# One block for both phases, and values that stay in SBUF, in a fused patch-embedding, attention and masked-attention kernel

## What was changed

- Both phases are in one block; a function `first_ended` waits for the stores only on GpSimd, SyncE and VectorE, where they next use the space.
- `va` and `vta` hold the values of all pairs in SBUF; ScalarE copies a pair's values in two operations. `v_rows` is gone: its stores, its loads and the five copies of each pair. GpSimd copies each sample's values beside their ones in `vm`, in three copies.
- One pair's values are made at the end of the first phase, nine without a break but for the class steps, six within the second phase's first two steps (as before).
- `sim_parts` is laid out anew and loaded in two parts; the sum over heads is eight matmuls, and the class steps work on 64 partitions of 82 tokens.
- The stages of the first phase stand in another order on PE, ACT and DVE.

```diff
-def values_out(nc, act, va, vta, scratch, p, first, tails, done, before, stored):
-    j = p % 2
-    main = va[:, j, :, 0:17 * H].rearrange("p b (h c) -> p b h c", c=17)
-    nc.scalar.activation(main[:, :, :, 0:DH], first.rearrange("p (b h d) -> p b h d", b=2, h=H), ACT.Copy, scale=1 / UP).then_inc(done, 1)
-    for b in range(2):
-        ...
-        for e in range(2):
-            ...
-            nc.scalar.activation(dst[:, :, e, 0:DH], src[:, :, e, :], ACT.Copy, scale=1 / UP).then_inc(done, 1)
-    act.wait_ge(done, VOUT * (before + 1))
-    for i, t in enumerate((va, vta)):
-        act.dma_start(scratch["v"][2 * p:2 * p + 2, :, i * VP:i * VP + VP].rearrange("b p x -> p b x"), t[:, j, :, :]).then_inc(stored[j], 16)
+def values_out(nc, va, vta, p, first, tails, done):
+    nc.scalar.activation(va[:, 2 * p:2 * p + 2, :].rearrange("p b d -> p (b d)"), first, ACT.Copy, scale=1 / UP).then_inc(done, 1)
+    nc.scalar.activation(vta[0:PT, p, :], tails[0:PT, 0:D], ACT.Copy, scale=1 / UP).then_inc(done, 1)
...
     # first phase, SyncE
+            def load_sums(m):
+                sp.wait_ge(st_s[m], 64 * NPAIR // 2)
+                for i in range(2):
+                    sp.dma_start(sn[:, i, m * 2 * T:(m + 1) * 2 * T],
+                                 scratch["sim"][i, :, :, m * 2 * T:(m + 1) * 2 * T].rearrange("g h t -> (g h) t")).then_inc(ld_sn[m], 16)
...
-                for j in range(2):
-                    sp.wait_ge(st_q[j], 96 * NPAIR // 2)
...
+            load_sums(1)
     # first phase, the order on PE
-                (3, NPAIR, ptrans), (2, NPAIR, qproj), (1, NPAIR, t1), (3, NPAIR, context), (4, NPAIR, qcols),
-                (2, NPAIR, scores), (2, NPAIR, vproj), (LASTV, 1, first_values(0)), (4, NPAIR, kcols), (3, NPAIR, t2),
-                (4, NPAIR, simparts)] + [(LASTV, 1, first_values(p)) for p in range(1, VFIRST)], 0, *LOOP, NS, 2)
+                (3, NPAIR, ptrans), (2, NPAIR, qproj), (3, NPAIR, context), (4, NPAIR, qcols), (1, NPAIR, t1),
+                (2, NPAIR, scores), (LASTV, 1, first_values), (4, NPAIR, simparts), (4, NPAIR, kcols),
+                (2, NPAIR, vproj), (3, NPAIR, t2)], 0, *LOOP, NS, 2)
...
     # second phase, GpSimd
+            def values(n, k, half):
+                p, b = pair_of(n, half, k), k % 2
+                need(pool, s["pv_done"], 4 * (n - 3))
+                pool.wait_ge(va_ready, upto(2 * p + 2, 2 * NPAIR))
+                ...
+                pool.tensor_copy(main[:, :, 0:DH], va[:, bass.ds(n, 1), :].rearrange("p a (h d) -> p (a h) d", d=DH)).then_inc(s["vm_ready"], 1)
+                for e in range(2):
+                    ...
+                    pool.tensor_copy(dst[:, :, e, 0:DH], src[:, :, e, :]).then_inc(s["vm_ready"], 1)
     # second phase, PE
+            pe.wait_ge(s1["k_lo"], NPAIR)
+            meanwhile = {3 * VSUMS: similarity, 3 * VSUMS + 1: turned, 3 * VSUMS + 4: extremes, 3 * VSUMS + 5: spread_range}
+            for m in range(3, 3 * VEARLY):
+                if m in meanwhile:
+                    meanwhile[m]()
+                vproj(m // 3, m % 3)
     # second phase, ACT
+            load_xc(act, NXC)
+            act.wait_ge(ld_sn[1], 32)
+            nc.scalar.activation(sn[:, 0, 2 * T:4 * T], sn[:, 0, 2 * T:4 * T], ACT.Sqrt).then_inc(nrm_ready, 1)
+            for p in range(1, VEARLY):
+                v_evac(p)
```

More of the change, by code:

```diff
@@ L31 @@
 UP = 16.0
-VFIRST = 4
+NXC = 4
+HT = T // 2
 HALVES = ((0, 0), (0, 1), (1, 0))
@@ L136 @@
-VOUT = 5
-def first_phase(nc, keep, scratch, xt, txt, w_tok, b_tok, a_wqt, a_wkt, a_wv, f_wqkv, f_wqt, f_g, f_wp, f_bp, consts):
-    con, ident16, ident, h0, ht, wv2, wp, bp, va, vta = keep
+        va = sb("va", [P, B, D])
+        vta = sb("vta", [P, NPAIR, D])
+        xc = [sb(f"xc{j}", [P, 2 * KC, 2 * T], F16) for j in range(NXC)]
+        SIM_PLACE = B - 6
+        sn = va[:, SIM_PLACE:B, :].rearrange("p b d -> p (b d)")[:, 0:8 * T].rearrange("p (i t) -> p i t", i=2)
+        regs = sb("regs", [4 * H, 3, HT])
@@ new lines, in fusion_program, with sem @@
+        cls = sb("cls", [4 * H, 4, HT], F16)
+        ones2 = sb("ones2", [2, 4 * H])
+        ident = con[:, C_ID:C_ID + P]
+        keep = (con, ident16, ident, h0, ht, wv2, wp, bp, va, vta, xc, sn, regs, cls, ones2)
+        def sem(name):
+            return whole.enter_context(nc.semaphore(name))
+        with nc.Block() as block:
+            stored = first_phase(nc, block, sem, keep, scratch, xt, txt, w_tok, b_tok, a_wqt, a_wkt, a_wv, f_wqkv, f_wqt, f_g, f_wp, f_bp, consts)
+            second_phase(nc, block, stored, keep, scratch, consts16, out)
@@ new lines, in values_out, with first_phase @@
+def values_out(nc, va, vta, p, first, tails, done):
+    nc.scalar.activation(va[:, 2 * p:2 * p + 2, :].rearrange("p b d -> p (b d)"), first, ACT.Copy, scale=1 / UP).then_inc(done, 1)
+    nc.scalar.activation(vta[0:PT, p, :], tails[0:PT, 0:D], ACT.Copy, scale=1 / UP).then_inc(done, 1)
+def first_phase(nc, block, sem, keep, scratch, xt, txt, w_tok, b_tok, a_wqt, a_wkt, a_wv, f_wqkv, f_wqt, f_g, f_wp, f_bp, consts):
+    con, ident16, ident, h0, ht, wv2, wp, bp, va, vta, xc, sn, regs, cls, ones2 = keep
@@ L211, in first_phase @@
                  "sim_done sim_evac dve_turn pool_turn sp_turn").split()
-        s = {n: sem(n) for n in names}
+        s = {n: sem(f"first_{n}") for n in names}
         st_he = [sem(f"st_he{j}") for j in range(3)]
@@ L215, in first_phase @@
         st_k = [sem(f"st_k{j}") for j in range(2)]
-        ld_xc, first_v, first_va, padded = sem("ld_xc"), sem("first_v"), sem("first_va"), sem("padded")
-        st_v = [sem(f"st_first_v{j}") for j in range(2)]
+        ld_xc = [sem(f"ld_xc{j}") for j in range(NXC)]
+        ld_sn = [sem(f"ld_sn{j}") for j in range(2)]
+        v_out, va_ready, nrm_ready, class_step = (sem(m) for m in ("v_out", "va_ready", "nrm_ready", "class_step"))
         st_x = [sem(f"st_x{j}") for j in range(2)]
@@ L233, in by_dim, with load_xc @@
             return t.rearrange("p (m d s) -> p m s d", s=GH, d=DH)
+        def load_xc(eng, p):
+            eng.dma_start(xc[p % NXC][:, :, :], scratch["x2"][:, :, p * 2 * T:(p + 1) * 2 * T]).then_inc(ld_xc[p % NXC], 16)
         def transposed_parts():
@@ new lines, in _, with weights, rstd, emit @@
+        @block.gpsimd
+        def _(pool):
+            for i, (t, value) in enumerate(((ht[32:64, :, :], 0.0), (p2[:, P:P + PT], 0.0), (mx[96:P, :], 0.0),
+                                            (mv1[96:P, :, :], 0.0), (mv2[96:P, :, :], 0.0), (su[:, :], 1.0),
+                                            (mhalf[:, :], -0.5), (wg[:, :, :, :], 0.0),
+                                            (regs[:, 0, :], 0.0), (regs[:, 1, :], 1.0), (regs[:, 2, :], 0.0), (regs[0:32, 0, 0:REG], -MASKED),
+                                            (regs[0:32, 1, 0:REG], 0.0), (regs[0:32, 2, 0:REG], 1.0), (cls[:, :, :], 0.0), (ones2[:, :], 1.0))):
+                pool.memset(t, value).then_inc(s["cleared"], 1)
+                pool.wait_ge(s["cleared"], i + 1)
+            def weights(n, k, half):
+                pool.wait_ge(s["gss_ready"], 1)
+                pool.tensor_tensor(grn[:, :], gss[:, :], mhalf[:, 0:KC], ALU.pow).then_inc(s["grn_ready"], 1)
+                pool.wait_ge(s["grn_ready"], 1)
+            def rstd(mv, ve, rs, i):
+                def emit(n, k, half):
+                    pool.wait_ge(s[f"mv{i}_done"], (n + 1) * 3)
+                    pool.sem_inc(s["pool_turn"], 1)
+                    pool.tensor_scalar(ve[:, :], mv[:, :, 1], EPS, 1.0, ALU.add, ALU.mult).then_inc(s[f"ve{i}_done"], 1)
+                    pool.wait_ge(s[f"ve{i}_done"], n + 1)
+                    pool.tensor_tensor(rs[:, :], ve[:, :], mhalf[:, :], ALU.pow).then_inc(s[f"rs{i}_done"], 1)
+                    pool.wait_ge(s[f"rs{i}_done"], n + 1)
+                return emit
+            def register_copies(n, k, half):
+                pool.wait_ge(s["q_lo"], n + 1)
+                pool.sem_inc(s["pool_turn"], 1)
+                for i in range(2):
+                    t3 = qhl[k][:, i, :, :, :].rearrange("p c b t -> p (c b) t")
+                    pool.tensor_copy(t3[:, :, T:TQ], t3[:, :, 0:REG]).then_inc(s["q_dup"], 1)
+                    pool.wait_ge(s["q_dup"], 2 * n + i + 1)
+                    pool.sem_inc(s["pool_turn"], 1)
+            run_steps(pool, [(1, 1, weights), (1, NPAIR, rstd(mv1, ve1, rs1, 1)), (3, NPAIR, rstd(mv2, ve2, rs2, 2)), (4, NPAIR, register_copies)],
+                      0, 6, 16, NS, 2)
@@ L806, in second_phase @@
+    ended = [(m, 96 * NPAIR // 2) for m in st_q + st_k] + [(m, 64 * NPAIR // 2) for m in st_s] + [(m, 16 * NPAIR // 2) for m in st_x]
+    return s, ended, load_xc, ld_sn, ld_xc, v_out, va_ready, nrm_ready, class_step
+def second_phase(nc, block, first, keep, scratch, consts16, out):
+    con, ident16, ident, h0, ht, wv2, wp, bp, va, vta, xc, sn, regs, cls, ones2 = keep
```

(228 more changed lines are left out.)

1486 lines of the change are left out of this document (612 added, 874 removed).

## What the kernel has to compute

```python
h = concat([patchify(x) @ W.T + b, txt], axis=1)
e = layernorm(h)
h = h + softmax(causal((e @ W_Q) @ (e @ W_K).T / 16)) @ (e @ W_V)        # first phase
q, k, v = split_heads(layernorm(h) @ W_qkv)                              # 16 heads of 16
sim = (normalised(g) * normalised(q[:, 5:])).sum(-1).mean(-1)            # per token, over the heads
sim = (sim - sim.min()) / (sim.max() - sim.min())                        # extremes over ALL samples
pos = sim > 0.9
# a token attends to 5 registers and to the tokens of its own class; the registers take the mean over both classes
out = where(pos, attn(keys=registers + pos), attn(keys=registers + not pos))   # second phase
h = h + out @ W_proj + b_proj
```

## Baseline

| | |
|---|---|
| time, median of 3 runs (lowest to highest) | 685.36 us (685.17 to 688.64) |
| profiled execution: its own time | 681.94 us |
| its span in the profile | 680.1 us |
| PE busy | 583.2 us (86%) |
| DVE busy | 431.6 us (63%) |
| ACT busy | 342.0 us (50%) |
| POOL busy | 83.7 us (12%) |
| DMA | 84.98 MB, mean 125 GB/s |

### One profiled run, no edit

One profiled execution on the slowest core, in us unless ns is written; L12 is line 12 of the kernel. 1 busy time (PEld: TensorE's weight loads), 2 busy tenths in 40 slices (PEclk: granted clock), 3 DMA queues, 4 the chain that ended last, 5 costly groups with the idle time before them and its releaser, 6 DMA issues.

```text
span 680.1 us, 23558 instructions
## 1 busy us (share of the span) xinstructions
PE 583.2 (86%) x8385; PEld 409.0 (60%) x8385; DVE 431.6 (63%) x1155; ACT 342.0 (50%) x842; POOL 83.7 (12%) x157
## 2 busy tenths in 40 slices
PE   4786999999999998773784889998999999999996
PEld 3664777677676776452552566665666666666664
DVE  0358667888788865302532777787877777777742
ACT  0044446555564555143323656666666656566563
POOL 3111111212112210002001011001111111110010
PEclk9897999999999999796898699999999999999999
DMA  6730154565665757998998344343334333444211
GB/s 219 234 111 28 54 112 111 124 117 133 132 114 127 122 99 168 113 179 194 253 237 239 86 121 121 101 118 97 104 108 118 111 95 103 114 118 116 69 39 41
DMA packets 118008, 84.98 MB, mean 125 GB/s; under 512 B 67680, under 2 KB 105184, under 8 KB 117960
## 3 DMA queue, kind: packets, MB, share of 16 engines
q1 hardware_dynamic: 105032, 72.21, 46.0%
q10 hardware_dynamic: 12928, 12.13, 6.8%
HBM read 45.68 MB, written 39.13 MB: 125 GB/s over the span
## 4 chain that ended last, share of the span: by engine, by line
PE 33%; DVE 6%; issue 5%; DMA 5%; ACT 3%; ACTq 1%; DVEq 0%; SPq 0%
PE pO L1130 11%; PE pX L1039 7%; PE pB L1087 7%; DVE mx L1319 4%; DMA v_rows<-vta 4%; PE pX L1151 2%; PE pX L1167 2%; ACT os L1236 1%; PE pX L1158 1%; PE pA L1087 1%; ACT vta L130 1%; DMA em<-sim_parts 1%; DVE rd L1335 1%; ACT va L124 1%; ACTq L133 1%
## 5 line engine op out<-in xcount | busy, mean ns | idle before, releaser
L1319 DVE TENSOR_REDUCE mx<-pA 128x3 f32<-128x492 f32 x256 | 161.6, 663 | 79.6 <-PE pA L1087 77.1
L1248 ACT ACTIVATE em<-pB 128x507 f32<-128x507 f32 x256 | 139.3, 589 | 40.3 <-PE pB L1087 40.1
L1087 PE MATMUL pB<-qs,ks 51*64 51x169 f16 (+1 forms) x1536 | 90.4, 242 | 13.3 <-issue 7.0
L1130 PE MATMUL pO<-em,vm 128*32 128x169 f32 x2048 | 94.9, 314 | 0.0
L1087 PE MATMUL pA<-ks,qs 50*64 50x164 f16 (+1 forms) x1536 | 88.8, 241 | 2.5 <-DMA ks<-class_rows 1.5
L1087 PEld LDWEIGHTS pB<-qs,ks 51*64 51x64 f16 (+1 forms) x1536 | 55.2, 104 | 49.8 <-issue 47.5
L1130 PEld LDWEIGHTS pO<-em,vm 128*32 128x32 f32 x2048 | 57.7, 110 | 24.9 <-issue 7.7
L424 PE MATMUL pP<-x2t,wqk 128*128 128x328 f16 x384 | 62.1, 314 | 4.4 <-DVE qhl L663 2.3
L923 POOL TENSOR_TENSOR hb<-h,bp 128x512 f32<-128x512 f32 x16 | 20.6, 1284 | 313.8 <-DVE ot L1368 262.0
L1039 PE MATMUL pX<-wp,of 128*128 128x256 f32 (+2 forms) x256 | 53.1, 397 | 6.3 <-DVE of L1354 6.3
L1087 PEld LDWEIGHTS pA<-ks,qs 50*64 50x64 f16 (+1 forms) x1536 | 52.8, 106 | 4.8 <-issue 4.8
(11 more groups left out here) (170 smaller groups left out, 969.4 us busy)
## 6 DMA issues: line engine op xcount, KB each, us to landing
vm<-v_rows SPq DMA_DIRECT2D x32, 288.0 KB, 4.1
q_stack<-qhl SPq DMA_DIRECT2D x96, 84.5 KB, 4.2
k_stack<-khl SPq DMA_DIRECT2D x96, 82.0 KB, 4.0
qs<-q_stack SPq DMA_DIRECT2D x58, 132.0 KB
ks<-k_stack SPq DMA_DIRECT2D x58, 128.1 KB
x_split<-x2t SPq DMA_DIRECT2D x16, 328.0 KB, 5.8
v_rows<-va ACTq DMA_DIRECT2D x16, 288.0 KB, 4.6
v_rows<-vta ACTq DMA_DIRECT2D x16, 288.0 KB, 6.2
```

The source lines that it names most:

```text
L1087: mm = pe.matmul(bank[c][GAP * m:GAP * m + w, u * rw:(u + 1) * rw], left[k][at:at + rows, slot * lw + c0:slot * lw + c0 + w], right[k][at: ...
L1130: mm = pe.matmul(pO[32 * q:32 * q + 32, turn // 2, (turn % 2) * TQ:(turn % 2 + 1) * TQ], vm[k][:, part * VP + 17 * h:part * VP + 17 * h + ...
L1248: nc.scalar.activation(em[:, i, :], pB[i % 2][:, 0:3 * TQ], ACT.Exp).then_inc(s["e_ready"], 1)
L1319: dve.tensor_reduce(mx[k % 2][:, 3 * first:3 * first + 3], pA[first % 2][:, 0:3 * T].rearrange("p (u t) -> p u t", t=T), AX_X, ALU.max).th ...
```

## A guess before measuring

The prediction took the passage between the phases to be bound by round trips, not by an engine. Logits some 34 us sooner, nothing counted for the new order, gave 685.4 - 34 = 651 us, 634 to 664 in 8 cases of 10.

## Measured

Change in run time: -2.6%.

| | before | after |
|---|---|---|
| time, median (lowest to highest) | 685.26 us (684.87 to 688.64) | 667.35 us (665.64 to 670.13) |
| ratio, 95% interval | | 0.974 (0.9714 to 0.9766) |
| span of the profiled execution | 680.1 us | 666.7 us |
| PE, DVE, ACT, POOL busy | 583.2, 431.6, 342.0, 83.7 us | 579.2, 429.3, 330.1, 119.5 us |
| moved by DMA | 84.98 MB | 66.11 MB |

The account below looks back on a forecast made before the run.

Parts of the forecast that it names:

- 366.12 us in the chain of waits: Between the phases, kernel before: the time the prediction took for the first logits, from which it counted the gain.
- 34 us: Passage between the phases: the logits were to start some 34 us sooner, giving 651 from 685.4 us.
- 332 us: Passage: estimated end of the pairs' values, with seven pairs at 17.5 us plus 8 us for lower clock and class steps.
- The three waits of ScalarE for the stores of values: Passage: 8.61 + 7.21 + 10.02 = 25.8 us for two buffers' stores to DRAM, all to leave the chain.
- PE was to idle until about 306 us: Passage: after two pairs' values, the third waits for ScalarE, which stands behind the load of the last similarity sums.
- 293: Passage: about 293 us, where the first phase's projections end and two pairs' values were to run at once.
- some 6 us each for store and load of the last sums: Passage: estimated times of the similarity sums' trip to DRAM and back, behind the idle until about 306 us.
- The new order: First phase: could give little, since PE idles 1.6 us in 40; nothing was counted for it.
- The second phase was to keep its pace: Second phase: GpSimd, busy 7.55 of 40 us and less later, has room for three copies a sample; pace stays.
- The way to a slower kernel: First phase: new order breaks the overlap, 3 us more on 16 pairs, 48 against 34 gained, 699 us; slower 0.03.

## Afterwards

### Why the prediction was wrong

The main cause of the gain: two parts of the change make the kernel faster, the new order of the first phase (0.9 to 1.2 points of the ratio to the kernel before, when it alone is put back) and the missing stores of the values to DRAM (1.0 to 1.4). With both put back the kernel took 675.48 us beside 676.88 for the kernel before (ratio 0.9976), and the changed kernel on the same chip 657.21 (0.9701). The main cause of what was missing: in the first phase's last step the square root over the even pairs' similarity sums, which go to DRAM and back, stands on ScalarE ahead of the copy of the last pair's q, and PE waited 15.2 us for that q. With these sums handled after the last pair the kernel took 652.3 us beside 678.07 (ratio 0.9597), so this order cost 7 to 10 us. What the other parts of the change bring net of such a stall is 0.2%, with an interval that includes none.

The point where the sum failed first is its start. The prediction read 366.12 us in the chain of waits as the first logits. That line is the last set of logits A (those for the maxima) of the second sample. A timeline of PE in the kernel before shows both:

```profile
340.60 0.55 PE L1087 MATMUL pA<-ks,qs 50*64 50x164 f16 x12 [1.47 <-DMA ks<-class_rows]
...
366.05 0.42 PE L1087 MATMUL pA<-ks,qs 50*64 50x164 f16 x12
```

Two of the three waits for stores that the prediction took to stand ahead of the logits, 7.21 us from 343.77 and 10.02 us from 353.16, come after the first of them. So 34 us was the distance from the end of one stage before to the estimated beginning of it after (332 us). Like against like, the first logits moved from 340.60 to 338.43 us, and the last of the second sample from 366.05 to 354.27. With the estimate of 332 us kept, the first logits would have come 8.6 us sooner. The first two samples then gave another 13.8: from the first logits A to the first logits B (those with the shift) it took 20.53 us instead of 34.33.

Point by point:

- The three waits of ScalarE for the stores of values, 25.8 us, were to leave the chain. The mechanism was right, the size was not. With six buffers in the kernel before, which removes just this wait, the ratio was 0.9936; other transfers were due nearly as late: PE then waited 6.5 us for the class rows instead of 1.5. With the stores put back into the changed kernel, and no wait for them, it was 0.9839. In these runs a wait on the chain was worth no more than the distance to the next one.
- PE was to idle until about 306 us behind the load of the sums. The third pair's values began at 315.31 us, and their two forerunners at 302.58, not 293. The prediction saw that the sums would hold the copies of values, and missed that they also hold the last pair's q: 15.2 us of PE in this profile, 7.4 us in a second one. It counted some 6 us each for store and load of the last sums. These took 6.18 and 3.88 us, but behind the stalled q the sums themselves were finished only at 298.10 us, and SyncE issued six stores of q ahead of them.
- The new order was to give nothing. Wrong. PE idled 1.6 us in 40 before and 0.3 after; over the 160 us from 80 to 240 that is some 5 us. A pair took 13.60 us instead of 14.05, some 7 us on 16 pairs (estimate), and GpSimd's last step on a pair's variance, near the end of the first phase, came 5.9 us sooner. With the old order alone put back a pair took 14.05 us again and the ratio was 0.9825. The row that was cited, PE busy 38.36 of 40 us, already held this gain.
- The second phase was to keep its pace. Nearly: from the first logits B to the end it took 307.7 us instead of 305.2, and 306.3 in a second profile of the changed kernel. What takes the 1 to 3 us was not tried.
- One block for both phases: with all engines made to wait for the first phase's stores again the ratio was 0.9715, no different from the changed kernel (0.974 and 0.9701).
- The way to a slower kernel, an order that breaks the overlap, did not come about.

### What to carry to other kernels

Before a time from the chain is used as the beginning of a stage, look at a timeline for the first instruction of it: the chain here showed the last of eight sets of logits, 25 us after the first. When work that waits for a round trip through DRAM is put into an engine's stream, put it behind everything that another engine needs and that could run now, and look at what the engine that issues its store has to issue first: one square root of 0.48 us, ahead of two copies that TensorE was waiting for, cost 7 to 10 us here. And an idle share that looks negligible in one window should be multiplied by the length of the phase.

### What was not expected of the hardware

How long the same transfers take differed between runs far more than the time of the engines. From 120 to 240 us the changed kernel sent 37,004 and 37,904 packets in its two profiles (queue, kind: packets, MB, share of 16 engines), in the first

```profile
q1 hardware_dynamic: 37004, 14.91, 81.5%
```

and in the second

```profile
q1 hardware_dynamic: 37904, 15.21, 58.7%
```

while PE was busy 39.5 us or more of each 40 in both. The first phase hides it; the passage does not, and a store of the sums there took 10.21 us or 3.97. The Trainium skill, "DMA: Bandwidth & Descriptors", section "Latency and other measured facts", says that the latency of HBM grows under load and that a DMA's fixed cost shrinks when the load is lighter. This core's own traffic does not bear that out as the cause: from 270 to 290 us the DMA engines moved 104 GB/s in the profile with the landing of 10.21 us and 110 GB/s in the one with 3.97, at a share of 1.32 and 0.61. The Trainium skill gives there 2 us at high load for the latency of HBM; the two landings lie 6 us apart. What slowed the transfers no run here shows.

After the 10.6 us wait that was left with the sums moved, PE's clock had fallen: the same 24 matmuls took 4.55 us, and 2.49 us a little later; the granted clock from 290 to 310 us was 0.57 of full speed, near the lower of its two levels, 1.2 of 2.4 GHz (timeline of that run):

```profile
298.41 4.55 PE L1032 MATMUL pB<-wv,xc 128*128 128x256 f16 x24 [10.56 <-ACT vta L135]
...
311.81 2.49 PE L1032 MATMUL pO<-wv,xc 128*128 128x256 f16 x24
```
